# A graph layer's prologue on Trainium2: x loaded by columns on all 128 partitions in one transfer, and its rows made by turning it on TensorE

## The chip, the cores and the metric

The kernel runs on one core of one Trainium2 chip. The metric is the device time of one execution in microseconds, of which a run gives one value. The profile comes from one further execution on the same kind of core.

## The reference, cut to what matters

There are 5120 nodes with 64 features each. `x` is 5120 x 64, `adj` is 5120 x 5120, both float32.

```python
# layer 0 (nu = 2048 users, 3072 items)
u = par_u[0] * par_u[1] * (diag_u[:, None] * x[:nu] @ W_u) + x[:nu]
i = par_i[0] * par_i[1] * (diag_i[:, None] * x[nu:] @ W_i) + x[nu:]
e = concatenate([u, i])                    # 5120 x 64
h = adj @ (adj.T @ e)
x = layernorm(x + layernorm(h) * gamma + beta + x)
# layer 1: the last 100 neighbours of each row, weighted by halves
support = x @ weight
mask = adj != 0
rank = cumsum(mask, axis=1)
w = mask * where(rank > deg - k, 0.5 ** (deg - rank), 0)   # k = min(deg, 100)
x = layernorm(x + w @ support + bias)
```

The change touches only how `e` is computed and how `x` comes on chip. Everything from `adj.T @ e` on is the same.

## The kernel before

The nodes are cut into 40 blocks of 128 (in turned order: items are blocks 0 to 23, users are blocks 24 to 39). Five queues of instructions (SP for loads, TensorE, VectorE, ScalarE, GpSimd) run side by side and wait for one another on semaphores that are written by hand. The work has these stages:

- The prologue: `x` comes in twice. By columns, as `xT`, it is the stationary operand of the products `x @ W`; by rows, as `X`, it is added to them and is used again in the norms later. The items' columns lie on partitions 0 to 63, the users' on 64 to 127, each in a transfer of its own. SP issues, in this order: the weights `w0`, the two parts of `xT`, the per-node factors `nodes`, the four parameters `pars`, `X` (1280 KB), and then five tiles of the adjacency matrix (1280 KB each). One queue carries all of them in order.
- While these come in, TensorE runs `WARM` = 24 products of 512 columns whose results nobody reads, and then waits for `w0_in` and `xT_in`. Then it computes the 40 products `x @ W`, eight blocks to a bank, in five groups (`E_ORDER`), with `xw_made` counted up at the end of each. VectorE scales a group by `nodes` out of PSUM and adds `X` (two steps in `e_step`), and has `e` in `e_all`. GpSimd copies the first blocks of `e` into `e_now`, which is the stationary operand of the next stage.
- Stage A: 80 tiles of `adj` by rows, five slots in a ring (`A_RING`), each tile multiplied by a block of `e` into banks 0 to 4 (`tile_times_e`, one f32 product of 512 columns per 512 columns of the tile, even and odd ones on the two column halves of the array). Between them TensorE turns the masked and counted rows that VectorE makes of 48 of the tiles (`count_rows`, `turn_rows`), through banks 5 to 7. SP loads a tile into a slot when TensorE has used it and VectorE has masked it. The tiles are taken in a fixed order, and stage A begins on TensorE behind the last product of the prologue, since TensorE takes its instructions in order.
- Stage B and stage C: `h` by column tiles with the ranks made beside it, the first layer norm, then the weighted sum of layer 1 and the last norm. None of this is touched.

On VectorE the five groups of the prologue come first, then `count_rows` of the first tile. ScalarE has nothing to do in the prologue of this kernel but its table load; its first instruction of stage A waits for the first turned rows.

## Time and profile before

| | us |
|---|---|
| median of 3 runs | 700.14 |
| lowest, highest | 699.84, 704.21 |
| the profiled execution's own time | 699.65 |
| its span in the profile | 697.7 |
| mean granted TensorE clock in it | 0.988 of full speed |

Busy time in the span: TensorE 677.2 us (97%), VectorE 465.4 us (67%), ScalarE 379.8 us (54%), GpSimd 24.1 us (3%). The span is what the profiler sees from the first to the last instruction; the own time of an execution is 1.95 us longer. Times in rows count from the start of the span.

### The profile page before, as it was taken

The numbers are of one execution on the slowest core, as the hardware profiler recorded it, in microseconds if no ns is written. First come the engines' busy times: TensorE is split into PE (matmuls) and PEld (weight loads), VectorE is DVE, ScalarE is ACT, GpSimd is POOL, SyncE is SP. The second block draws the span as 40 slices with busy tenths as digits, with TensorE's granted clock in tenths as the row PEclk, the third lists the DMA queues.
The fourth block names the chain that finished last, engine by engine and source line by source line (L and its number), as shares of the span: only waits on it lengthen the run. The fifth ranks groups of instructions, "written<-read, shape, count | busy, mean of one in ns | idle before, by whom it ended". The sixth has DMA issues, their size and how long they took to land.

```text
span 697.7 us, 18843 instructions
## 1 busy us (share of the span) xinstructions
PE 677.2 (97%) x7680; PEld 362.7 (52%) x7680; DVE 465.4 (67%) x493; ACT 379.8 (54%) x671; POOL 24.1 (3%) x59
## 2 busy tenths in 40 slices
PE   8999999999999999799999999999999999999995
PEld 5545555555555455555655556444444444465552
DVE  2889999999999998423644546526337417568884
ACT  0166565665666665877777767522131322477773
POOL 2001010101001000000000000000000000000000
PEclk8799999999999999999999999999999999999999
DMA  8999999999999999699999999999999999635501
GB/s 279 393 415 380 423 414 425 403 426 404 410 407 403 423 400 422 246 312 353 334 358 333 363 334 352 376 398 376 385 417 424 414 391 377 256 124 200 176 1 76
DMA packets 35441, 240.78 MB, mean 345 GB/s; under 512 B 4032, under 2 KB 4288, under 8 KB 14528
## 3 DMA queue, kind: packets, MB, share of 16 engines
q1 hardware_dynamic: 29632, 226.95, 83.4%
q10 hardware_dynamic: 5760, 13.11, 4.7%
q8 instruction: 39, 0.64, 0.3%
q14 instruction: 10, 0.08, 0.0%
HBM read 225.63 MB, written 14.42 MB: 344 GB/s over the span
## 4 chain that ended last, share of the span: by engine, by line
PE 91%; DVE 4%; ACT 2%; issue 1%; DMA 1%; SPq 0%; ACTq 0%; DVEq 0%
PE psum L626 25%; PE psum L490 23%; PE psum L601 17%; PE psum L522 7%; PE psum L669 6%; PE psum L673 5%; PE psum L519 4%; PE psum L476 2%; DMA w_bytes<-x_cols 1%; PE psum L570 1%; DVE halves L917 1%; PE psum L579 1%; DVE halves L905 1%; DVE halves L1021 1%; ACT w_bytes L745 1%
## 5 line engine op out<-in xcount | busy, mean ns | idle before, releaser
L626 PE MATMUL psum<-adj,t 128*64 128x256 f32 (+1 forms) x1216 | 205.3, 447 | 1.2 <-ACT hT L794 1.2
L745 ACT ACTIVATE w_bytes<-psum,odd 128x512 f32 (+1 forms) x200 | 129.8, 686 | 111.1 <-PE psum L522 109.5
L490 PE MATMUL psum<-adj,e_now 128*64 128x512 f32 x640 | 170.5, 600 | 0.1
L917 DVE TENSOR_TENSOR_SCAN halves<-halves 128x1280 bf16<-128x1280 bf16 x48 | 137.0, 2854 | 1.7
L626 PEld LDWEIGHTS psum<-adj,t 128*64 128x64 f32 x1216 | 80.1, 137 | 62.6 <-issue 56.6
L601 PE MATMUL psum<-halves,hi_mid 128*64 128x512 bf16 x800 | 100.2, 380 | 1.6 <-DVE halves L1021 1.5
L1029 DVE TENSOR_SCALAR halves<-adj 128x2560 bf16<-128x2560 f32 x32 | 47.6, 1493 | 76.7 <-DMA adj<-adj_cols 52.4
L669 PE MATMUL psum<-halves,rest_w 128*64 128x256 bf16 x624 | 83.6, 285 | 1.6 <-issue 1.6
L673 PE MATMUL psum<-halves,rank_w 128*64 128x256 bf16 x640 | 85.1, 273 | 0.0
L522 PEld LDWEIGHTS psum<-big_ident,halves 128*64 128x64 bf16 x960 | 54.6, 110 | 24.6 <-issue 24.3
L519 PEld LDWEIGHTS psum<-minus_ident,halves 128*64 128x64 bf16 x960 | 55.3, 110 | 23.1 <-issue 20.5
L832 ACT ACTIVATE hi_mid<-psum 128x256 uint8<-128x256 f32 x160 | 52.9, 383 | 22.5 <-PE psum L673 22.2
L601 PEld LDWEIGHTS psum<-halves,hi_mid 128*64 128x64 bf16 x800 | 44.9, 110 | 37.9 <-issue 3.4
L669 PEld LDWEIGHTS psum<-halves,rest_w 128*64 128x64 bf16 x624 | 34.6, 106 | 57.0 <-ACT stage L832 17.6
L519 PE MATMUL psum<-minus_ident,halves 128*64 128x128 bf16 x960 | 63.6, 219 | 0.4 <-DVE halves L917 0.4
L832 ACT ACTIVATE stage<-psum 128x256 uint8<-128x256 f32 x160 | 52.9, 383 | 20.0 <-PE psum L673 19.7
L522 PE MATMUL psum<-big_ident,halves 128*64 128x128 bf16 x960 | 63.7, 219 | 0.0
L522 PEld LDWEIGHTS psum<-minus_ident,halves 128*64 128x64 bf16 x960 | 36.1, 110 | 44.2 <-issue 35.0
L984 DVE TENSOR_REDUCE norm<-psum 128x256 f32<-128x512 f32 x10 | 6.9, 690 | 77.2 <-PE psum L570 77.2
L601 PE MATMUL psum<-halves,low 128*64 128x512 bf16 (+1 forms) x480 | 56.9, 344 | 0.0
L905 DVE TENSOR_SCALAR halves<-adj 128x2560 bf16<-128x2560 f32 x32 | 47.4, 1481 | 13.2 <-PE psum L522 13.2
L490 PEld LDWEIGHTS psum<-adj,e_now 128*64 128x64 f32 x640 | 38.9, 139 | 27.8 <-issue 26.9
(86 smaller groups left out, 638.2 us busy)
## 6 DMA issues: line engine op xcount, KB each, us to landing
adj<-adj_cols SPq DMA_DIRECT2D x80, 1280.0 KB, 8.5
adj<-adj_rows SPq DMA_DIRECT2D x64, 1280.0 KB, 9.0
t<-adj_rows SPq DMA_DIRECT2D x16, 1280.0 KB, 9.3
adj<-w_spill SPq DMA_DIRECT2D x8, 1280.0 KB, 5.8
w_spill<-hi_mid ACTq DMA_DIRECT2D x16, 320.0 KB, 8.4
w_spill<-stage ACTq DMA_DIRECT2D x16, 320.0 KB, 8.7
adj<-row_spill SPq DMA_DIRECT2D x2, 1280.0 KB, 7.8
X<-x_rows SPq DMA_DIRECT2D x1, 1280.0 KB, 9.3
```

Of the source, the lines that this page charges most:

```text
L490: last = nc.tensor.matmul(bank(c // 2)[low_row:low_row + D, :], e_now[:, r, :], a_slot(j % A_RING)[:, k * CHUNK:(k + 1) * CHUNK], start=fi ...
L519: nc.tensor.matmul(to[lo:hi, :], halves[:, SCAN_0 + cols:SCAN_0 + cols + D], minus_ident[:, :], start=True, stop=False)
L522: last = nc.tensor.matmul(to[lo:hi, :], two[:, upper, cols:cols + D], (minus_ident if SINGLE[half] else big_ident)[:, :], start=SINGLE[hal ...
L601: last = nc.tensor.matmul(out_bank[upper * D:(upper + 1) * D, c0:c1], third(part, b), weights_of(place, b, c0, c1, resident), start=first ...
L626: last = nc.tensor.matmul(bank(H_BANK)[upper * D:(upper + 1) * D, c0:c1], t[:, UNIT * g + b, :], adj[:, g % RING, b * CHUNK + c0:b * CHUNK ...
L669: nc.tensor.matmul(to[lo:hi, :], rest_w[:, lo:hi], slot((g_ + 3) % RING)[:, at_:at_ + HALF], start=False, stop=False, skip_group_check=True)
L673: last = nc.tensor.matmul(to[lo:hi, :], rank_w[:, lo:hi], slot((g + 3) % RING)[:, at:at + HALF], start=False, stop=True, skip_group_check= ...
L745: nc.scalar.activation(to, bank(turn_bank(i, n, last_tile)), ACT.Relu, bias=odd[:, int(SINGLE[half]):int(SINGLE[half]) + 1])\
L832: nc.scalar.activation(stages[place][:, n * HALF:(n + 1) * HALF], bank(n % 2)[:, 0:HALF], ACT.Relu).then_inc(ranks_out, 1)
L905: nc.vector.tensor_scalar(two[:, :, cols].rearrange("p two (b k) -> p b two k", k=D), a_slot(j % A_RING).rearrange(by_two, two=2, k=D), 0. ...
L917: scanned = nc.vector.tensor_tensor_scan(scan, odds, evens, start, ALU.add, ALU.add)
L1029: nc.vector.tensor_scalar(slot((g + 3) % RING), adj[:, g % RING, :], 0.0, None, ALU.not_equal).then_inc(masks_made, 1)
```

## The change

- The host stacks the columns of the first 20 blocks of `x` over those of the last 20, so that `x_cols` is 128 x 2560 and comes in with one transfer of 1280 KB, the first that SP issues. The load of `X` by rows is gone.
- `W_i` and `W_u` (side by side, on both halves of the partitions), the per-node factors and the parameters are one array `small` of 128 x 172 floats; ScalarE issues its load ahead of its table load.
- The warm-up has 12 products instead of 24.
- The groups are four blocks of the lower and four of the upper half (`E_GROUP` = 4, five groups). For each of four places TensorE issues the product of the lower block (partitions 0 to 63), that of the upper block (partitions 64 to 127), and then the transposes of both, which give the rows of `x`. Products and transposes go to four different banks; even groups use banks 4 to 7, odd ones banks 0 to 3.
- ScalarE copies the transposes of each group from PSUM to `X` (512 floats per partition and group). VectorE scales the products as before and adds `X` after waiting for `X_copied`.
- From the third group on TensorE waits until VectorE has finished the group before the last. Stage A gets a wait on its first tile: the first half for the fourth group of `e` to be done (banks 0 to 3 free), the second for the scaling of the fifth (bank 4 free).

```diff
--- before.py
+++ after.py
@@ -144,17 +144,17 @@
 E_STEPS0 = 2
 
 
-E_GROUP = 8
-E_ORDER = (0, 3, 1, 4, 2)
+E_GROUP = 4
+E_GROUPS = BLOCKS // 2 // E_GROUP
 CONSTS_FIRST = 7
 CONSTS = 15
-WARM = 24
+WARM = 12
 NORM_STEPS = 20
 LAST_STEPS = 8
 
 
 def adjacency_layers(
-    nc, x_rows, x_cols, adj_rows, adj_cols, w_layer0, w_layer1, per_node, rows_rep, pars_rep, out
+    nc, x_cols, adj_rows, adj_cols, small, w_layer1, rows_rep, out
 ):
 
     row_spill = nc.dram_tensor("row_spill", [ROWS - SPILL_ROW, 2, P, WIDE // 4], F32, kind="Internal").ap()
@@ -187,15 +187,15 @@
         minus_ident = sb("minus_ident", [P, P], BF16)
         big_ident = sb("big_ident", [P, P], BF16)
         shift = sb("shift", [P, 1], BF16)
-        nodes = sb("nodes", [P, BLOCKS], F32)
         odd = sb("odd", [P, 2], F32)
-        pars = sb("pars", [P, 4], F32)
         par_prod = sb("par_prod", [P, 2], F32)
         w1 = sb("w1", [P, D], F32)
         eps = sb("eps", [P, 1], F32)
 
-        xT = w_bytes[:, 0:4 * (N - N_USERS)].bitcast(F32)
-        w0 = low[:, 0:2, :].rearrange("p four d -> p (four d)").bitcast(F32)
+        xT = w_bytes[:, 0:2 * N].bitcast(F32)
+
+        head = low[:, 0:6, :].rearrange("p six d -> p (six d)").bitcast(F32)
+        w0, nodes, pars = head[:, 0:2 * D], head[:, 2 * D:2 * D + BLOCKS], head[:, 2 * D + BLOCKS:2 * D + BLOCKS + 4]
 
         reps = e_now[:, 0:3, :]
 
@@ -230,14 +230,13 @@
 
         gamma, beta, bias = (reps[:, i, :].unsqueeze(1).to_broadcast([P, PER_CHUNK, D]) for i in range(3))
 
-        w0_in = sem("w0_in")
+        head_in = sem("head_in")
         xT_in = sem("xT_in")
-        nodes_in = sem("nodes_in")
-        X_in = sem("X_in")
         small_in = sem("small_in")
         adj_in = [sem(f"adj_in{s}") for s in range(A_RING)]
         consts_made = sem("consts_made")
         xw_made = sem("xw_made")
+        X_copied = sem("X_copied")
         pars_made = sem("pars_made")
         e_step = sem("e_step")
         e_staged = sem("e_staged")
@@ -273,6 +272,21 @@
         stored = sem("stored")
         block = ctx.enter_context(nc.Block())
 
+        def xw_bank(k, h):
+
+            return bank(4 * (1 - k % 2) + h)
+
+        def x_bank(k, h):
+            return bank(4 * (1 - k % 2) + 2 + h)
+
+        def both_halves(blocks, k):
+
+            return blocks[:, :, :].rearrange("p (h b) d -> p h b d", h=2)[:, :, E_GROUP * k:E_GROUP * (k + 1), :]
+
+        def both_banks(k, first):
+            return bank(4 * (1 - k % 2) + first, 2).rearrange("p (h c) -> p h c", h=2)[:, :, 0:E_GROUP * D].rearrange(
+                "p h (b d) -> p h b d", d=D)
+
         def chunk_rows(j):
             return X[:, bass.ds(j * PER_CHUNK, PER_CHUNK), :]
 
@@ -326,13 +340,7 @@
                 sp.dma_start(a_slot(s), source[bass.ds(at, TILE)].rearrange("(p c) -> p c", p=P))\
                     .then_inc(adj_in[s], 16)
 
-            sp.dma_start(w0, w_layer0).then_inc(w0_in, 16)
-            items = N - N_USERS
-            for low_row, c0, c1 in ((0, 0, items), (D, items, N)):
-                sp.dma_start(xT[low_row:low_row + D, 0:c1 - c0], x_cols[:, c0:c1]).then_inc(xT_in, 16)
-            for dst, src in ((nodes[:, :], per_node), (pars[:, :], pars_rep)):
-                sp.dma_start(dst, src).then_inc(nodes_in, 16)
-            sp.dma_start(X[:, :, :], x_rows).then_inc(X_in, 16)
+            sp.dma_start(xT, x_cols).then_inc(xT_in, 16)
             for s in range(A_RING):
                 load_tile(rows_flat, s * TILE, s)
 
@@ -443,9 +451,9 @@
 
             for r in range(BODY_ROWS):
 
-                pool.wait_ge(e_step, E_STEPS0 + 2 * (E_ORDER.index(row_of(0, r) // E_GROUP) + 1))
+                pool.wait_ge(e_step, E_STEPS0 + 2 * (row_of(0, r) % (BLOCKS // 2) // E_GROUP + 1))
                 nc.gpsimd.tensor_copy(e_now[:, r, :], e_all[:, row_of(0, r), :]).then_inc(e_staged, 1)
-            pool.wait_ge(e_step, E_STEPS0 + 2 * len(E_ORDER))
+            pool.wait_ge(e_step, E_STEPS0 + 2 * E_GROUPS)
             with pool.Fori(1, BODIES) as body:
                 for r in range(BODY_ROWS):
 
@@ -464,17 +472,21 @@
             for _ in range(WARM):
                 nc.tensor.matmul(bank(Z_BANK), minus_ident[:, :], shift[:, :].to_broadcast([P, CHUNK]),
                                  start=True, stop=True)
-            pe.wait_ge(w0_in, 16)
-            pe.wait_ge(xT_in, 16 * 2)
-            for i, group in enumerate(E_ORDER):
-                if i >= 3:
-
-                    pe.wait_ge(e_step, E_STEPS0 + 2 * (i - 3) + 1)
-                for b in range(E_GROUP * group, E_GROUP * (group + 1)):
-                    items = (N - N_USERS) // P
-                    low_row, at = (0, b * P) if b < items else (D, (b - items) * P)
-                    last = nc.tensor.matmul(bank(5 + i % 3)[:, b % E_GROUP * D:(b % E_GROUP + 1) * D],
-                                            xT[low_row:low_row + D, at:at + P], w0[low_row:low_row + D, :], start=True, stop=True)
+            pe.wait_ge(head_in, 16)
+            pe.wait_ge(xT_in, 16)
+            for k in range(E_GROUPS):
+                if k >= 2:
+
+                    pe.wait_ge(e_step, E_STEPS0 + 2 * (k - 1))
+                for q in range(E_GROUP):
+                    at = (E_GROUP * k + q) * P
+                    for h, (lo, hi) in enumerate(COLUMNS):
+                        w = COLUMNS[0 if BLOCKS // 2 * h + E_GROUP * k + q < (N - N_USERS) // P else 1]
+                        nc.tensor.matmul(xw_bank(k, h)[:, q * D:(q + 1) * D], xT[lo:hi, at:at + P],
+                                         w0[lo:hi, w[0]:w[1]], start=True, stop=True)
+                    for h, (lo, hi) in enumerate(COLUMNS):
+                        last = nc.tensor.transpose(x_bank(k, h)[:, q * D:(q + 1) * D], xT[lo:hi, at:at + P],
+                                                   ident[lo:hi, lo:hi])
                 last.then_inc(xw_made, 1)
 
 
@@ -483,6 +495,9 @@
                 if half == 0:
 
                     pe.wait_ge(e_staged, BODY_ROWS * body + r + 1)
+                if first and r == 0:
+
+                    pe.wait_ge(e_step, E_STEPS0 + 2 * (E_GROUPS - 1) + half)
                 pe.wait_ge(adj_in[j % A_RING], 16 * (2 * body + j // A_RING + 1))
                 for k in range(UNIT):
                     c = half * UNIT + k
@@ -506,7 +521,7 @@
                     pe.wait_ge(row_counts, m + 1)
                 if first and n == 0:
 
-                    pe.wait_ge(e_step, E_STEPS0 + 2 * len(E_ORDER))
+                    pe.wait_ge(e_step, E_STEPS0 + 2 * E_GROUPS)
                     pe.wait_ge(consts_made, CONSTS)
                 if not (first and n < 3):
 
@@ -720,7 +735,12 @@
         @block.scalar
         def _(act):
 
+            nc.scalar.dma_start(head[:, 0:2 * D + BLOCKS + 4], small).then_inc(head_in, 16)
             nc.scalar.preload_act_table_set("sqrt_and_others")
+
+            for k in range(E_GROUPS):
+                act.wait_ge(xw_made, k + 1)
+                nc.scalar.activation(both_halves(X, k), both_banks(k, 2), ACT.Copy).then_inc(X_copied, 1)
 
 
             row_flat = row_spill.rearrange("q h p c -> q h p c")
@@ -929,8 +949,8 @@
                                     (rest_w[:, :], -float(1 - h))):
                     nc.vector.memset(tile[h * D:(h + 1) * D, :], value).then_inc(halves_filled, 1)
 
-            dve.wait_ge(nodes_in, 16 * 2)
-            v4 = pars[:, :].rearrange("p (k two) -> p k two", two=2)
+            dve.wait_ge(head_in, 16)
+            v4 = pars.rearrange("p (k two) -> p k two", two=2)
             nc.vector.tensor_tensor(par_prod[:, :], v4[:, :, 0], v4[:, :, 1], ALU.mult).then_inc(pars_made, 1)
             dve.wait_ge(pars_made, 1)
             items = (N - N_USERS) // P
@@ -939,17 +959,15 @@
             nc.vector.tensor_scalar(nodes[:, items:BLOCKS], nodes[:, items:BLOCKS], par_prod[:, 0:1], None, ALU.mult)\
                 .then_inc(e_step, 1)
             dve.wait_ge(e_step, E_STEPS0)
-            for i, group in enumerate(E_ORDER):
-                blocks = slice(E_GROUP * group, E_GROUP * (group + 1))
-                dve.wait_ge(xw_made, i + 1)
-                nc.vector.tensor_tensor(
-                    e_all[:, blocks, :], bank(5 + i % 3).rearrange("p (b d) -> p b d", d=D),
-                    nodes[:, blocks].unsqueeze(2).to_broadcast([P, E_GROUP, D]), ALU.mult).then_inc(e_step, 1)
-                if i == 0:
-                    dve.wait_ge(X_in, 16)
-                dve.wait_ge(e_step, E_STEPS0 + 2 * i + 1)
-                nc.vector.tensor_tensor(e_all[:, blocks, :], e_all[:, blocks, :], X[:, blocks, :], ALU.add)\
-                    .then_inc(e_step, 1)
+            for k in range(E_GROUPS):
+                e_blocks = both_halves(e_all, k)
+                scale = nodes.rearrange("p (h b) -> p h b", h=2)[:, :, E_GROUP * k:E_GROUP * (k + 1)]
+                dve.wait_ge(xw_made, k + 1)
+                nc.vector.tensor_tensor(e_blocks, both_banks(k, 0),
+                                        scale.unsqueeze(3).to_broadcast([P, 2, E_GROUP, D]), ALU.mult).then_inc(e_step, 1)
+                dve.wait_ge(X_copied, k + 1)
+                dve.wait_ge(e_step, E_STEPS0 + 2 * k + 1)
+                nc.vector.tensor_tensor(e_blocks, e_blocks, both_halves(X, k), ALU.add).then_inc(e_step, 1)
 
             dve.wait_ge(consts_made, CONSTS_FIRST)
             count_rows(0, 0, 0)
@@ -1113,7 +1131,7 @@
                         last_norm(jc, 1)
 
 
-_INS = ["x_rows", "x_cols", "adj_rows", "adj_cols", "w_layer0", "w_layer1", "per_node", "rows_rep", "pars_rep"]
+_INS = ["x_cols", "adj_rows", "adj_cols", "small", "w_layer1", "rows_rep"]
 
 
 def kernel(x, adj, L0_gnn_W_u, L0_gnn_diag_u, L0_gnn_par_u, L0_gnn_W_i, L0_gnn_diag_i, L0_gnn_par_i,
@@ -1131,6 +1149,9 @@
     rows = np.stack([np.asarray(v) for v in (L0_gnn_ln_gamma, L0_gnn_ln_beta, L1_gnn_bias)])
     pars = np.concatenate([np.asarray(L0_gnn_par_u), np.asarray(L0_gnn_par_i)])
 
+    w0 = np.concatenate([np.asarray(L0_gnn_W_i), np.asarray(L0_gnn_W_u)], axis=1)
+    diag = np.concatenate([np.asarray(L0_gnn_diag_u), np.asarray(L0_gnn_diag_i)])[::-1][order].reshape(BLOCKS, P).T
+
     row_blocks = [SCANNED * body + r // 2 if r % 2 == 0 else ROWS + (BODY_ROWS - SCANNED) * body + r // 2
                   for body in range(BODIES) for r in range(BODY_ROWS)]
     by_rows = adj.reshape(BLOCKS, P, 2, WIDE)[row_blocks].transpose(0, 2, 1, 3).reshape(A_TILES, P, WIDE)
@@ -1138,15 +1159,12 @@
     cols = adj.reshape(CHUNKS, CHUNK, UNITS, UNIT, P)
     cols = np.concatenate([cols[RANKED:], cols[:RANKED]])
     arrays = {
-        "x_rows": x.reshape(BLOCKS, P, D).transpose(1, 0, 2),
-        "x_cols": x.T,
+        "x_cols": np.concatenate([x[:N // 2].T, x[N // 2:].T]),
         "adj_rows": by_rows,
         "adj_cols": cols.transpose(0, 2, 4, 3, 1).reshape(CHUNKS, UNITS, P, WIDE),
-        "w_layer0": np.concatenate([np.asarray(L0_gnn_W_i), np.asarray(L0_gnn_W_u)]),
+        "small": np.concatenate([np.concatenate([w0, w0]), diag, np.broadcast_to(pars, (P, 4))], axis=1),
         "w_layer1": np.concatenate([weight, weight], axis=0),
-        "per_node": np.concatenate([np.asarray(L0_gnn_diag_u), np.asarray(L0_gnn_diag_i)])[::-1][order].reshape(BLOCKS, P).T,
         "rows_rep": np.broadcast_to(rows, (P, 3, D)),
-        "pars_rep": np.broadcast_to(pars, (P, 4)),
     }
     arrays = {name: np.ascontiguousarray(a) for name, a in arrays.items()}
     nc = bacc.Bacc("TRN2", target_bir_lowering=False, num_devices=1)
```

## Rows read from the trace of the kernel before

**Rows 1.** The page of the profile: busy time by engine, and the chain that ended last.
```profile
PE 677.2 (97%) x7680; PEld 362.7 (52%) x7680; DVE 465.4 (67%) x493; ACT 379.8 (54%) x671; POOL 24.1 (3%) x59
...
PE 91%; DVE 4%; ACT 2%; issue 1%; DMA 1%; SPq 0%; ACTq 0%; DVEq 0%
```

**Rows 2.** The chain in order of time, first 32 us: start, duration, what.
```profile
0.82 0.40 SPq L329
...
1.27 0.56 SPq L332
1.89 8.28 DMA w_bytes<-x_cols
10.30 12.18 PE psum L476 x80
22.48 8.84 PE psum L490 x32
```

**Rows 3.** Stretches: busy time of each engine with instructions, TensorE's clock, DMA share, GB/s.
```profile
2.10:5.70 3.60, 3.60 (x9) 1.32 (x10) 0.00 (x0) 0.00 (x0) 1.95 (x8) 1.00 0.99 215
...
11.30:12.30 1.00, 1.00 (x15) 1.00 (x14) 0.00 (x0) 0.00 (x0) 0.00 (x0) 1.00 1.00 420
12.60:22.40 9.80, 9.80 (x58) 9.69 (x57) 5.32 (x8) 0.00 (x0) 1.00 (x5) 0.50 1.00 420
22.40:26.20 3.80, 3.80 (x11) 1.24 (x12) 3.61 (x4) 0.00 (x0) 0.00 (x0) 0.51 1.01 423
...
66.00:96.00 30.00, 29.87 (x426) 15.56 (x424) 28.23 (x16) 18.05 (x29) 2.99 (x5) 1.00 1.01 418
```

**Rows 4.** A DMA issue of the first 35 us: size, median us from issue to landing.
```profile
low<-w_layer SPq DMA_DIRECT2D x1, 32.0 KB, 1.7
```

**Rows 5.** Timeline, all engines, 0 to 31 us: start, duration, engine, line, operation, count, idle before.
```profile
2.08 7.13 PE L465 MATMUL psum<-shift,minus_ident 128*128 128x512 bf16 x24 [2.08 <-POOL minus_ident L412]
...
5.78 2.93 PEld L465 LDWEIGHTS psum<-shift,minus_ident 128*128 128x128 bf16 x14 [0.16 <-issue]
...
12.38 0.69 DVE L945 TENSOR_TENSOR hi_mid<-psum,nodes 128x512 f32<-128x512 f32 x1 [1.24 <-PE psum L476]
13.18 0.69 DVE L951 TENSOR_TENSOR hi_mid<-hi_mid,X 128x512 f32<-128x512 f32 x1
...
19.90 0.69 DVE L945 TENSOR_TENSOR hi_mid<-psum,nodes 128x512 f32<-128x512 f32 x1 [1.20 <-PE psum L476]
...
22.52 0.69 DVE L945 TENSOR_TENSOR hi_mid<-psum,nodes 128x512 f32<-128x512 f32 x1 [1.20 <-PE psum L476]
23.25 0.69 DVE L951 TENSOR_TENSOR hi_mid<-hi_mid,X 128x512 f32<-128x512 f32 x1
...
23.86 1.49 DVE L905 TENSOR_SCALAR halves<-adj 128x2560 bf16<-128x2560 f32 x1
...
25.38 2.82 DVE L917 TENSOR_TENSOR_SCAN halves<-halves 128x1280 bf16<-128x1280 bf16 x1
...
31.16 0.22 PE L519 MATMUL psum<-minus_ident,halves 128*64 128x128 bf16 x2
```

**Rows 6.** Single lines of TensorE: duration ns min/median/max, first and last start, operands.
```profile
L465 PE MATMUL psum<-shift,minus_ident x24: 378/379/634, 2.1 to 8.8; 128*128 128x512 bf16 x24
...
L476 PE MATMUL psum<-low,w_bytes x80: 272/418/472, 10.3 to 22.1; 64*128 64x64 f32 x80
...
L490 PE MATMUL psum<-adj,e_now x640: 592/592/1113, 22.4 to 274.4; 128*64 128x512 f32 x160
...
L558 PE MATMUL psum<-ident,hi_mid x20: 272/273/327, 281.7 to 284.0; 128*128 128x128 f32 x20
```

**Rows 7.** Timeline, a copy out of PSUM and transposes elsewhere.
```profile
281.04 2.55 ACT L764 ACTIVATE hi_mid<-psum 128x512 f32<-128x512 f32 x5
...
331.60 0.66 PE L570 MATMUL psum<-ident,hT 128*128 128x128 f32 x4
```

**Rows 8.** The chain in order of time, one step of stage A.
```profile
38.98 2.58 PE psum L490 x12
```

## The prediction

> **What bounds the kernel now.** First the page: TensorE is busy for 97% of the span and is 91% of the chain that ended last [rows 1]. So a microsecond of TensorE's order that is taken out counts in full, as long as nothing else is late behind it. Then the chain in order of time for the opening, because all of the change lies there [rows 2]: SP's first two issues, 8.28 us for the columns of x to land, then 80 records of the products x @ W (12.18 us), then stage A at 22.4. Then the same stretches with clock and DMA [rows 3]: the reader is to see that the queue moves only 215 GB/s while the 64-partition transfers run, though its share is full, and 420 later; and that TensorE's clock is at its lower level (0.50, 1.2 GHz) at least from 12.6 to 26.2, through most of the products and the first tiles of stage A. Last, stage A itself: TensorE is busy for 29.87 of 30 us, VectorE for 28.23, DMA share 1.01 [rows 3]. Three resources are close together there, TensorE ahead. The change shortens nothing behind the prologue, so what counts is how much earlier stage A starts, and whether VectorE and the tiles come forward as well.
>
> **When the products can start.** Before, x by columns was issued from 1.27 and landed at 10.16 [rows 2]. After, it is one transfer of 1280 KB, in form like a tile of adj. A small load issued at 0.82 lands after 1.7 us [rows 4], 1.3 MB at the 420 GB/s of [rows 3] take 3.1 us; landing at about 0.82 + 1.7 + 3.1 = 5.6. Bounds: at the slow rate of 215 GB/s it would be 6.1 us and 8.6. I take 5.6, since the load of X, on 128 partitions, fills the stretch from 11.3 to 12.3 and runs at 420. The small array (88 KB) goes over ScalarE's queue beside it, behind nothing; it is at worst as late as x, as 88 KB add 0.2 us at that rate.
>
> The warm-up: 24 products took 7.13 us from 2.08 [rows 5]. From 5.78 on 14 of their loads take 2.93 us, that is 0.21 each, and those before are twice as far apart. The twelve that go are fast ones: 12 x 0.21 = 2.6 us, the end moves from 9.2 to 6.6. So TensorE starts on x at 6.6, not at 10.3: 3.7 us, and x has 1 us to spare. In the bad case (8.6) 2.0 us of this are lost, partly hidden by VectorE's pace below.
>
> **What a group costs.** A product is two records (80 for 40 blocks), and at the lower clock VectorE gets a new group of 16 every 2.62 us (19.90 to 22.52) [rows 5]: 0.164 us a record. At the upper clock I take half, 0.082; the 15 records in 11.3 to 12.3 include about three begun before, each lasting 0.27, so some 12 starts in 1 us agree [rows 3, 6]. The first group needed 12.38 - 10.30 = 2.0 us for 16 records, 0.7 more than 16 x 0.082: a start-up that stays. After, a group has 16 product records and 8 transposes. That a transpose is one record is read from L558 (20 records for 20 transposes [rows 6]); its stationary operand is again 128 columns of x and its moving operand 64, so I price it like a product's record. Four transposes of 128 columns took 0.66 us, their last alone 0.27, so 0.13 each [rows 7]; half the columns can't cost more than that at the same clock, nor less than half of it, 0.065. If a transpose were two records after all, a group would have 32.
>
> So TensorE gets 120 records in place of 80. One behind the other, at the lower clock, that is 19.7 us. The question is whether upper and lower ones run side by side. The trace shows no operation on row halves next to each other; the nearest rows are the products of stage A, which alternate between column halves: 12 records of 512 columns in 2.58 us are 0.215 each [rows 8], as much as a bf16 product of the warm-up, though one of them is on record for 0.59 us and the bf16 one for 0.38 [rows 6], 0.21 more. So each seems to stream for twice as long, and two at once: overlap by column halves. I take full overlap for row halves too: 12 slots a group, 0.98 us at the upper clock and 1.97 at the lower. Bounds: no overlap (24 slots, 1.97 and 3.94).
>
> The Trainium skill, page "TensorE: Matmul & The Clock Gate", section "Part 3: Packing small matmuls — row/col tiling", says that products on different row groups run at once and that a weight load passes a running product only if its row group differs; no row here shows it, and the sum above would be the same by it. What speaks against the change is in its section "Part 2", on LDWEIGHTS: a load takes its columns divided by 1.2 ns, 107 ns for 128 columns, however many rows. By that rule 120 loads in line would take 12.8 us, stage A would start near 20, and the time would be 697.4 (a rival below); the 0.083 us a record at the upper clock [rows 3] don't agree with it, since each record has a load.
>
> **The clock.** It was full up to 12.3, 2 us into the products, and low from 12.6 on, through records that leave TensorE no idle time [rows 3]. The new stream is small products too, a third of them transposes. I take it that the clock holds until about 9.2 and is low from there on, and that stage A starts low again, as before, where its first 3.9 us were at 0.51 [rows 3]. That second part then cancels. (The same page, section "Part 4: PE-mode transpose", says that transposes don't raise the clock; the row shows only that products like these don't.)
>
> **The sum.** VectorE needs 12.38 to 13.87 for two steps, 1.49 us a group [rows 5], and now waits for ScalarE's copy of 512 floats too, 0.51 us [rows 7], which runs beside the 0.69 of the scaling: nothing, with 0.2 us of cover. Group 0: 6.6 + 0.7 + 1.0 = 8.3 on TensorE, 9.85 on VectorE. Group 1 is done at about 9.4 and by VectorE at 11.35. Group 2 waits for VectorE's group 0 (the new wait): 9.85 to 11.8. Group 3: 13.8. Group 4: 15.75, and its wait for group 2 (VectorE 12.2 to 13.7, with 0.4 for the last product to drain) is just met. Stage A waits for VectorE's group 3, 14.15 to 15.65: met by 0.1. Behind that wait stands all of stage A on TensorE, so a late VectorE would move the end one for one. The second half of the tile waits for the scaling of group 4, 16.8, and is reached at 15.8 + 2.15 at the soonest: nothing. Start of stage A: 15.8 in place of 22.4, 6.6 us earlier.
>
> Is anything else late? Tiles: X's 1280 KB are gone, x lands at 5.6, so the first tile is there at 8.7, then one every 3.1 us, the fifth at 21; the first half-speed tile alone takes TensorE over 4 us. VectorE: its last addition ended at 23.94 and will end at 17.6, 6.3 earlier, and then `count_rows` follows; the first turn came at 31.16, with mask and scan (23.86 to 28.20 [rows 5]) long done, 3 us of cover. GpSimd's copies need groups 0 and 1 only. SP issues the reloads when TensorE releases slots (tile by tile), and moves with it. So 6.6 us go out of the chain: 699.65 - 6.6 = 693.05 against the profiled execution; the median, 700.14, is 0.5 above that, and I say 693.0.
>
> **Rivals.**
> *The clock holds through the prologue.* For it: row halves side by side fill more of the array. Then VectorE's 1.49 us a group is the limit, the waits for it bind, and stage A waits for group 3: 8.35 + 4 x 1.49 = 14.3, and its first 3.8 us run at full speed, 1.9 us saved. 8.1 + 1.9 = 10.0: 689.7. Against it: 0.50 throughout 12.60 to 22.40 [rows 3].
> *Half the overlap:* the loads hide, the streams don't. The record then costs what 64 columns of a transpose cost in a row, 0.065 and 0.13 [rows 7]: group 0 at 8.9, group 1 at 11.7, then 3.1 each, 21.0: 1.4 us, 698.3. That the weight loads go in line whichever half they are for is the same case by another cause: no overlap finer than a load, a record between 0.065 and 0.164. (The page's 107 ns a load is this one, with its 697.4.) With transposes as two records and full overlap it is 16 slots, 18.5 and 695.7. And the change may not do what it says: with x no faster on 128 partitions and there at 8.6, almost all groups run at the lower clock, stage A starts at 19.1, 696.4. All of these lie between forecast and no change.
> *No overlap:* slower than before. Some 23 records fit in before the clock falls, 97 x 0.164 = 15.9 us follow: stage A starts at 25.1, 2.7 us late, 702.4, since the 40 transposes (6.6 us at the lower clock) cost more than warm-up and transfer give back. It decides from a slot cost at which five groups take over 15.8 us. Still worse would be a drain at each change of row half: 80 changes at 0.42 us [rows 6] and 40 records make 40 us, stage A at 47, 724.
>
> **Chances.** Forecast, 691.5 to 694.8 by itself: 0.48. Clock holds, 689 to 691.5: 0.15. Between, 694.8 to 698.8: 0.18. No overlap, about 702: 0.16. Drain: 0.03. The range takes in the first three, 689.3 to 698.8, and leaves out 0.19. One per cent, which is what a measurement of this kernel tells from nothing, is 7.0 us, so the line at 693.1 cuts through the forecast: half of its 0.48 and a little less, with the 0.15 and some for drift, make 0.39 faster; no change is 0.58, slower 0.03 (only the drain case is over 1%).
>
> **What would show it.** Right: the last x transfer landed by 6, 24 records a group ending about 2 us apart at the lower clock, overlapping starts of upper and lower ones, the first adj product at 15 to 16.5, stage A to the end unchanged in length. Wrong: a group spacing near 3.9 us (no overlap), VectorE's steps back to back with TensorE idle (clock held), or an opening 6.6 us shorter that stage A gives back, which would mean that VectorE or DMA, not TensorE, paces it.

## The result: 691.3 us, 1.4% faster, and the profile after

| | before | after |
|---|---|---|
| median us | 700.26 (4 runs) | 691.28 (4 runs, 689.72 to 692.38) |
| profiled execution's own time | 699.65 | 691.40 |
| ratio, 95% interval | | 0.986, 0.9825 to 0.9894 |
| beside other kernels later (6 runs) | 700.46 | 691.23, ratio 0.9868 (0.9842 to 0.9895) |

Two executions, one of e2 (1000 us) and one of e3 (2456 us), lie far outside all others and are left out of the medians and ratios below.

The time lies in the range and 1.7 us under the forecast. But it isn't the forecast's case that came: it is the first rival, the clock that holds. First the opening of the changed kernel as a timeline, in the columns of [rows 5].

```profile
0.82 0.41 ACTq L738 DMA_DIRECT2D low<-small  x1
0.82 0.38 SPq L343 DMA_DIRECT2D w_bytes<-x_cols  x1
...
2.09 5.30 PE L473 MATMUL psum<-shift,minus_ident 128*128 128x512 bf16 x12 [2.09 <-POOL minus_ident L420]
...
6.76 0.16 DVE L954 TENSOR_TENSOR par_prod<-low 128x2 f32<-128x2 f32 x1 [5.07 <-DMA low<-small]
...
7.59 0.23 PE L488 MATMUL psum<-ident,w_bytes 64*128 64x64 f32 x2
7.59 0.31 PEld L485 LDWEIGHTS psum<-low,w_bytes 64*128 64x128 f32 x4
...
7.88 0.23 PE L488 MATMUL psum<-ident,w_bytes 64*128 64x64 f32 x2
...
8.79 0.69 DVE L966 TENSOR_TENSOR hi_mid<-psum,low 128x512 f32<-128x512 f32 x1 [1.47 <-PE psum L488]
...
10.34 0.44 PE L485 MATMUL psum<-low,w_bytes 64*128 64x64 f32 x4 [0.51 <-DVE hi_mid L970]
...
14.72 7.09 PE L505 MATMUL psum<-adj,e_now 128*64 128x512 f32 x32
```

The two products (four records) and two transposes of one place follow those of the last after 0.285 us (the L488 rows are the first two of a chain of such steps). Six records one behind the other would have taken 0.49 us at the 0.082 us of the prediction; e1 below shows that upper and lower ones run side by side. TensorE stands still for 0.51 us before 10.34, until VectorE has finished a group, and stage A begins at 14.72 instead of 22.41. Its 32 first records take 7.09 us, against 8.84 in [rows 2].

The same stretches as in [rows 3], with the columns of those: the load of x, the first two groups, the other three, the first tiles, and a piece at the start of stage B.

```profile
3.00:6.00 3.00, 3.00 (x9) 1.07 (x8) 0.00 (x0) 0.00 (x0) 1.27 (x5) 1.00 1.07 439
7.40:9.80 2.40, 2.40 (x48) 2.29 (x48) 0.90 (x2) 0.60 (x1) 0.00 (x0) 1.00 1.06 448
9.80:14.60 4.80, 4.07 (x74) 3.67 (x72) 4.43 (x7) 1.80 (x3) 1.01 (x5) 1.00 1.00 425
14.80:20.00 5.20, 5.20 (x26) 2.12 (x28) 5.06 (x4) 0.47 (x1) 0.57 (x1) 1.00 0.99 413
276.80:280.40 3.60, 3.49 (x32) 3.00 (x34) 0.00 (x0) 1.88 (x5) 0.00 (x0) 0.53 0.19 73
```

The queue moves 439 GB/s while x comes in, not 215. The clock is 1.00 from the products of the prologue on and through the first tiles (in the first row, which lies in the warm-up, the column can't be relied on; see e6). In 9.80 to 14.60 VectorE is busy for 4.43 of 4.80 us and TensorE for 4.07: VectorE sets the pace. The last row is a loss: 0.53 at the start of stage B, where the kernel before had 1.00.

To see where the gain stays, one needs a mark late in the kernel. GpSimd's last copy of a block of e (start, duration, engine, line) is a good one, and the starts of h's transposes (duration min/median/max, first and last start). Before:

```profile
244.16 0.27 POOL L453 COPY e_now<-hi_mid 128x64 f32 x1 [5.63 <-PE psum L490]
...
L570 PE MATMUL psum<-ident,hT x40: 272/273/329, 331.6 to 599.5; 128*128 128x128 f32 x40
```

After:

```profile
234.63 0.27 POOL L461 COPY e_now<-hi_mid 128x64 f32 x1 [5.63 <-PE psum L505]
...
L585 PE MATMUL psum<-ident,hT x40: 272/273/329, 323.6 to 591.2; 128*128 128x128 f32 x40
```

At the last copy the changed kernel is 9.53 us ahead (7.7 from the start of stage A, 1.8 from first tiles at full clock). At the first transpose of h it is 8.0 ahead, at the end 8.25. Of the 1.5 us between the first two marks, 1.4 go at the start of stage B, where the clock is low (see e8, e11 and e12), and 0.1 at the end of stage A.

### The profile page after: what moved, and what is told of

It is laid out like the page before. It is cut to its first block, busy times and chain, and to the rows that moved or that the text cites. A ratio compares the mean times of both kernels' runs of the same rounds, so it can differ in the third digit from the quotient of the medians.

```text
span 689.4 us, 18905 instructions
## 1 busy us (share of the span) xinstructions
PE 669.9 (97%) x7708; PEld 358.2 (52%) x7708; DVE 465.1 (67%) x493; ACT 382.3 (55%) x676; POOL 25.3 (4%) x59
## 4 chain that ended last, share of the span: by engine, by line
PE 89%; DVE 5%; ACT 2%; DMA 2%; issue 2%; POOL 0%; ACTq 0%; DVEq 0%; SPq 0%; POOLq 0%
PE psum L641 25%; PE psum L505 21%; PE psum L616 17%; PE psum L537 7%; PE psum L684 6%; PE psum L688 5%; PE psum L534 4%; DMA adj<-adj_rows 2%; DVE halves L925 1%; PE psum L585 1%; DVE halves L937 1%; PE psum L473 1%; PE psum L594 1%; DVE halves L1039 1%; ACT w_bytes L765 1%
## 5 line engine op out<-in xcount | busy, mean ns | idle before, releaser
L852 ACT ACTIVATE stage<-psum 128x256 uint8<-128x256 f32 x160 | 52.7, 381 | 20.1 <-PE psum L688 19.8
```

What stands on the lines that cost most here:

```text
L852: nc.scalar.activation(stages[place][:, n * HALF:(n + 1) * HALF], bank(n % 2)[:, 0:HALF], ACT.Relu).then_inc(ranks_out, 1)
```

## The experiments

Each kernel is told by its time, its ratio to the kernel before on the same chip, and two marks from its profile: start of stage A on TensorE and GpSimd's last copy ("last copy"). The marks repeat better than the time: the last copy is at 234.63 and 234.72 in the two profiles of the changed kernel, and at 234.32 in e8, which has the same prologue but whose clock rose sooner in the warm-up. So differences under 0.4 us at a mark say nothing. Single times of the changed kernel lie between 689.35 and 693.18. Each mark comes from one profile.

| run | us | ratio (95%) | stage A | last copy |
|---|---|---|---|---|
| before | 699.65 (profiled) | 1 | 22.4 | 244.16 |
| changed | 691.28 | 0.986 (0.9825 to 0.9894) | 14.7 | 234.63 |
| e1, halves in turn | 698.31 | 0.9969 (0.995 to 0.9988) | 21.6 | 243.19 |
| e2, two transfers | 697.61 | 0.9962 (0.9941 to 0.9984) | 20.6 | 241.41 |
| e3, rows loaded | 692.82 | 0.9888 (0.9836 to 0.9941) | 15.6 | 237.24 |
| e4, before, gap closed | 698.79 | 0.9992 (0.9968 to 1.0017) | 19.8 | 241.32 |
| e5, 24 warm-up products | 692.12 | 0.99 (0.9863 to 0.9936) | 17.3 | 237.24 |
| e6, 4 of them | 694.83 | 0.9932 (0.99 to 0.9964) | 17.9 | 239.46 |
| e7, by need | 690.79 | 0.9871 (0.983 to 0.9911) | 13.6 | 234.64 |
| e8, clock held later | 688.91 | 0.9852 (0.9816 to 0.9887) | 14.3 | 234.32 |
| e9, additions on GpSimd | 690.61 | 0.986 (0.983 to 0.9889) | 12.9 | 234.33 |
| e10, rows loaded, scale first | 693.47 | 0.99 (0.9868 to 0.9931) | 13.2 | 237.28 |
| e11, changed again | 691.23 | 0.9868 (0.9842 to 0.9895) | 14.8 | 234.72 |
| e12, e9 and e8 together | 689.64 | 0.9853 (0.983 to 0.9876) | 13.0 | 234.52 |

### Side by side or one after the other (e1)

```diff
-for q in range(E_GROUP):
-    for h, (lo, hi) in enumerate(COLUMNS):
-        ...
+for h, (lo, hi) in enumerate(COLUMNS):
+    for q in range(E_GROUP):
+        ...
```

> The changed kernel, but in each group all eight records-pairs of the lower half come first and those of the upper half behind them, so neighbours are on the same row half; the work, the banks and the waits are the same. If upper and lower ones overlap in the changed kernel (six records in 0.285 us there), six take about 0.49 us here, a group 1.97 us instead of 1.15, and stage A starts about 3 us later than 14.7. On the clock two theories. Gap theory (the clock of the kernel before fell because TensorE stood idle 1.1 us ahead of the products): it holds here too, stage A at 17.5 to 18, time 694 to 695. Density theory (it held because upper and lower ones fill the array together): it falls within the prologue, groups then take up to 3.9 us, stage A at 20 to 24 and its first tiles slow, time 697 to 702. Rival to overlap (no overlap in the changed kernel, just the higher clock): nothing changes, 691.3.

The order alone costs 7.0 us (8.6 at the last copy). VectorE's steps of the third to fifth group start 3.11 us apart:

```profile
15.45 0.69 DVE L965 TENSOR_TENSOR hi_mid<-psum,low 128x512 f32<-128x512 f32 x1 [2.41 <-PE psum L487]
...
18.56 0.69 DVE L965 TENSOR_TENSOR hi_mid<-psum,low 128x512 f32<-128x512 f32 x1 [1.62 <-PE psum L487]
...
21.67 0.69 DVE L965 TENSOR_TENSOR hi_mid<-psum,low 128x512 f32<-128x512 f32 x1 [1.62 <-PE psum L487]
```

```profile
8.00:11.00 3.00, 3.00 (x43) 3.00 (x42) 0.97 (x2) 0.60 (x1) 0.00 (x0) 1.00 1.01 427
12.00:21.40 9.40, 9.40 (x71) 9.40 (x70) 3.70 (x6) 1.34 (x3) 0.77 (x4) 0.50 0.99 415
```

The second fence is stretches of the same profile: the clock is 1.00 up to 11 and 0.50 from 12 (it fell at about 11.4), although TensorE had not stood idle. So the gap theory fails for this stream: it fell without a gap, where the same records in the other order had held it. That this isn't one execution's chance is seen in the mean granted clock: 0.984 to 0.991 in all ten executions of e1, 0.994 to 0.998 in all ten of the changed kernel.

How large the overlap is has to be read within a half. Here are TensorE's records in the third group, at the low clock:

```profile
12.06 0.63 PE L485 MATMUL psum<-low,w_bytes 64*128 64x64 f32 x2
12.48 0.31 PE L487 MATMUL psum<-ident,w_bytes 64*128 64x64 f32 x1
12.59 0.63 PE L485 MATMUL psum<-low,w_bytes 64*128 64x64 f32 x2
13.02 0.31 PE L487 MATMUL psum<-ident,w_bytes 64*128 64x64 f32 x1
13.02 0.73 PE L485 MATMUL psum<-low,w_bytes 64*128 64x64 f32 x4
13.50 0.36 PE L487 MATMUL psum<-ident,w_bytes 64*128 64x64 f32 x2
13.61 0.63 PE L485 MATMUL psum<-low,w_bytes 64*128 64x64 f32 x2
```

One place on one half, three records, takes 0.53 us (12.06 to 12.59). In the next run, at the same clock, a place on both halves, six records, takes 0.53 us as well (a group of four places 2.13). So the overlap is a full factor of 2. A group of e1 takes 3.11 us and not 4.27 because at each change of half (13.02, x4) the last place of one half and the first of the other still run in a pair: six steps a group instead of eight. "Nothing changes" is out.

### x in two transfers (e2)

```diff
-sp.dma_start(xT, x_cols).then_inc(xT_in, 16)
+for lo, hi in COLUMNS:
+    sp.dma_start(xT[lo:hi, :], x_cols[lo:hi, :]).then_inc(xT_in, 16)
...
-pe.wait_ge(xT_in, 16)
+pe.wait_ge(xT_in, 16 * 2)
```

> The changed kernel with x by columns in two transfers of 64 partitions each, as before the change, 640 KB each. If 64 partitions move at half the rate (215 GB/s), x lands at about 8.7 instead of 6.5, and TensorE stands idle for about 1.3 us behind the warm-up. Gap theory: the clock then falls near 12 and stage A starts at 17 to 19 with slow first tiles, time 695 to 698. Density theory: the clock holds, stage A starts at about 16, time 692.6. Rival (the rate before was low for another reason, the strided rows of 12 KB and 8 KB): x lands as in the changed kernel, 691.3.

The chain in order of time, then stretches:

```profile
1.46 8.17 DMA w_bytes<-x_cols
9.76 0.69 PE psum L486 x4
```

```profile
3.00:9.00 6.00, 3.44 (x11) 1.09 (x9) 0.37 (x2) 0.00 (x0) 1.25 (x5) 0.98 0.96 218
9.80:20.60 10.80, 10.80 (x120) 10.71 (x120) 5.54 (x8) 2.39 (x4) 1.00 (x5) 0.50 1.01 424
```

Half the partitions, half the rate: 218 GB/s, x there at 9.63, 3.1 us later than after the change. The rows of x are contiguous here, so it wasn't the strided rows. TensorE stood idle for over 3 us, the clock fell, and the dense stream that holds it didn't raise it in 10.8 us. Cost at the last copy: 6.8 us. Of these 2.4 are the later start of the products (9.76 instead of 7.32, since the warm-up had hidden part of the transfer); the rest goes with the low clock. Stage A began at 20.6, later than the 17 to 19 of the gap theory, which had the clock fall only near 12.

### Rows loaded instead of turned (e3)

```diff
+sp.dma_start(X[:, :, :], x_rows).then_inc(X_in, 16)
...
-last = nc.tensor.transpose(x_bank(k, h)[...], xT[lo:hi, at:at + P], ident[lo:hi, lo:hi])
-nc.scalar.activation(both_halves(X, k), both_banks(k, 2), ACT.Copy).then_inc(X_copied, 1)
...
-dve.wait_ge(X_copied, k + 1)
+if k == 0:
+    dve.wait_ge(X_in, 16)
```

> The changed kernel with x by rows loaded by SP right behind x by columns (1280 KB) and no transposes and no copies on ScalarE: 16 records a group instead of 24. The pace is set by VectorE's 1.47 us a group in both, so I expect the same start of stage A to within 0.5 us (X lands near 9.7, one VectorE step late, so 15.0 to 15.5) and 691 to 692.5. If TensorE's 24 records were the limit, it would be 1 to 2 us faster. If the missing transposes matter for the clock (less in the array), it falls and the time is 694 to 697. The tiles come 3.1 us later, the first at about 13, which stage A should not feel.

X landed at 10.0; TensorE was busy for 0.36 of the 2 us from 9 to 11, and the clock fell at about 12.3. Stage A began 0.9 us late with slow tiles, which none of the expected cases had; 2.6 us at the last copy. The run doesn't separate the pause from the load; e10 does.

### The kernel before without its gap (e4)

```diff
-WARM = 24
+WARM = 30
```

> The kernel before with 30 warm-up products instead of 24, so that they reach past the landing of x at 10.2 and TensorE has no idle time ahead of the 80 records. Gap theory: the clock holds through the products, they take 6.6 us instead of 12.2, stage A starts at about 17.5 and its first tiles are at full speed, time 693 to 694. Density theory: the clock falls at about 12.5 to 13 all the same, stage A starts 0 to 0.6 us later than before, time 700 to 701.

```profile
15.00:16.00 1.00, 1.00 (x15) 1.00 0.98 410
16.00:17.00 1.00, 1.00 (x12) 0.63 1.07 451
17.00:18.00 1.00, 1.00 (x8) 0.50 0.97 410
```

(Stretches with TensorE's busy time and instructions, its clock, DMA share, GB/s.) Neither: in this profile the clock stayed at 1.00 until 16 without the gap (it had fallen by 12.6 [rows 3]) and then fell within the stream of single products. The profile is 2.8 us earlier at the last copy; the time's ratio (0.9992) doesn't show it. The ten executions of e4 have mean clocks from 0.984 to 0.993 and took 696.4 to 702.7 us, so the clock probably fell sooner in some of them. That the gap has a part in when the clock falls rests on this one profile; that it doesn't decide whether it falls is shown.

### How long the warm-up must be (e5, e6)

```diff
-WARM = 12
+WARM = 24      # e5
+WARM = 4       # e6
```

> The changed kernel with the 24 warm-up products of the kernel before. Twelve more at the upper clock are 12 x 0.21 = 2.6 us, all on the path, since x is there at 6.5. Stage A starts at 14.7 + 2.6 = 17.3 if, as after, the stream of both halves holds the clock; time 694. If the warm-up sets the clock's fate instead (24 products hold it for longer, as they did before the change up to 12.5), nothing differs, since it does not fall either way. If the start of the prologue were hidden behind VectorE's pace, it would cost less than 2.6.

> The changed kernel with 4 warm-up products: TensorE ends them at 3.9 and stands idle until x and the small array are there at about 6.7, the clock at its lower level. If a dense stream of both halves is enough to raise the clock as well as to hold it, the clock rises 3 to 4 us into the products, stage A starts at about 16 and the time is 692.5. If it only holds what big products have raised, as the run with two transfers suggests (24 records in 2.13 us at the lower clock and no rise), groups take 2.13 us, stage A starts at about 18 with slow first tiles, time 696.

e5: 2.6 us at both marks, as expected (the median, 692.1, is under the 694 I named; the ratio is 0.4% above the changed kernel's, 2.8 us). e6: 4.8 us at the last copy. Its four warm-up products ran at the low clock, about 0.43 us apart, so here the clock had never risen. Its 120 records take 10.7 us, TensorE never idle, with matmuls on record at 0.417 to 0.469 us as at the low clock, though the row says 1.00:

```profile
7.10:17.80 10.70, 10.70 (x120) 10.66 (x120) 5.98 (x11) 2.39 (x4) 1.01 (x5) 1.00 1.01 428
```

Here the clock column misleads. Ahead of a profile's first change of the clock it says 1.00; the warm-up's 0.43 us a product in all profiles says otherwise. Where there was no change yet, read the clock from durations.

### What bounds the prologue now (e7, e9, e10)

The lines that matter. The order of VectorE's steps shown is e7's. In e9 the additions of groups 1 to 4 are not in it. In e10, which has e3's load of X and neither transposes nor copies, it begins with the scaling of groups 0 and 1, and TensorE waits for scalings only.

```diff
+BY_NEED = (("scale", 0), ("add", 0), ("scale", 1), ("scale", 2), ("scale", 3), ("add", 1), ("scale", 4), ("add", 2),
+           ("add", 3), ("add", 4))                      # VectorE's order
-pe.wait_ge(e_step, E_STEPS0 + 2 * (k - 1))
+pe.wait_ge(e_step, e_done("scale", k - 2))
+pe.wait_ge(X_copied, k - 1)
-nc.vector.tensor_tensor(e_blocks, e_blocks, both_halves(X, k), ALU.add)
+nc.gpsimd.tensor_tensor(e_blocks, e_blocks, both_halves(X, k), ALU.add)   # e9: groups 1 to 4
```

> The changed kernel with VectorE's ten steps in another order (scale 0, add 0, scale 1, 2, 3, add 1, scale 4, add 2, 3, 4) and TensorE's waits for just what frees its banks: the scaling and ScalarE's copy of the group before the last, not the addition. In the changed kernel TensorE's groups start 1.4 to 1.5 us apart and take 1.15, so VectorE paces them. If that pace is the bound of the prologue, stage A starts at 13.0 to 13.4 instead of 14.7, and 0.4 of the gain may be lost at the first turned row, since VectorE's masks start no earlier: 690 to 690.5. Rival (VectorE's later steps hold stage A back): the first turned row comes at the same time as before, 691.3.

Stage A began at 13.6, 1.1 us sooner, and all of it was gone by 31.4; the last copy is at 234.64. The chain of e7 in order of time names who took it:

```profile
16.28 1.42 DVE halves L933
17.72 2.83 DVE halves L945
20.54 1.40 DVE halves L933
21.96 2.90 DVE halves L945
24.88 1.50 DVE halves L951
```

These are VectorE's masks and scans, which can't start before its ten steps are done.

> The kernel with the steps by need, and the additions of groups 1 to 4 on GpSimd instead of VectorE. In the run by need the chain went over VectorE from 15.7 to 26.4 us (last additions, masks and scans of the first tiles), so its 1.1 us at the start of stage A were lost by 31.4. With four additions of 0.6 to 0.7 us gone from VectorE its first mask starts at about 14.5 instead of 16.2, and the gain stays: the copy for the fourth block of the second body at 30.2 instead of 31.4, time 690.2 against 691.3. Rival (GpSimd's addition is slow or slows VectorE down): add 1 is late for the second block of e (needed 4.3 us into stage A), time 691 or more.

VectorE's first mask came at 13.61. Stage A began at 12.9, the copy I named at 31.05 (expected 30.2), the last copy is 0.3 us earlier. But in this profile the clock rose within the warm-up and the first group started at 6.8 instead of 7.3. In e8, with the changed kernel's prologue, it did too, and the last copy is as early (234.32). So a gain by GpSimd's additions isn't shown. GpSimd's additions took 1.27 us for the first and 2.5 on average for the other three, and VectorE's first scan and second mask beside them 3.77 and 2.49 instead of 2.82 and 1.47. But the chain names another resource, the tiles:

```profile
2.88 17.49 DMA adj<-adj_rows
```

> x by rows loaded instead of turned, as in the run with rows loaded, but with VectorE's steps by need (scale 0 and 1 ahead of add 0) and TensorE waiting for scalings only, so that it doesn't stand still until X lands at 10. If what made that run 1.5 us slower than the changed kernel was the pause and the clock that fell behind it, and not the load as such, the clock holds, stage A starts at 13 to 13.5 (first tile at 13.1), VectorE's first mask at about 15.8, and the time is 691: then turning instead of loading is worth nothing by itself. Rival (products alone, without the transposes, don't hold the clock): it falls at about 12, stage A starts with slow tiles, 692.5. Rival (the tiles, 3.1 us later, are now late): waits for the DMA in the first five tiles, 693.

The clock held in the profiled execution: products alone, side by side, can be enough, their durations 0.272 at the median. (Two of the four executions have a mean clock of 0.992, as e3's three have with 0.991 to 0.993, and two have 0.996; whether it held in all four is open.) Stage A began at 13.2, but its first tiles then waited for the DMA one by one, 3.1 us apart:

```profile
16.31 2.76 PE L509 MATMUL psum<-adj,e_now 128*64 128x512 f32 x10 [0.34 <-DMA adj<-adj_rows]
19.39 2.76 PE L509 MATMUL psum<-adj,e_now 128*64 128x512 f32 x10 [0.32 <-DMA adj<-adj_rows]
23.38 0.64 PE L509 MATMUL psum<-adj,e_now 128*64 128x512 f32 x1 [1.23 <-DMA adj<-adj_rows]
```

The last copy is at 237.28, 2.6 us behind e7 and the changed kernel. So turning x instead of loading it is worth 2.6 us at this mark as the prologue stands, by 1280 KB less ahead of the first tile, not by anything in the prologue itself. The times point the same way (693.5 against 691.2 for e11 beside it), but their intervals overlap. e3, which lost the clock as well, has its last copy at 237.24: behind late tiles the fallen clock cost nothing more.

### The low clock at the start of stage B (e8, e11, e12)

```diff
+pe.wait_ge(row_bytes, TURNS * (SCAN_TILES - 1))
+for _ in range(BUSY):                                    # BUSY = 8
+    nc.tensor.matmul(bank(Z_BANK), minus_ident[:, :], shift[:, :].to_broadcast([P, CHUNK]), start=True, stop=True)
 pe.wait_ge(t_made, CHUNKS // 2)
-pe.wait_ge(row_bytes, TURNS * (SCAN_TILES - 1))
```

The edit also moves one wait of TensorE ahead of the products. e11 is the changed kernel unaltered, e12 is e9 with this edit.

> The changed kernel with 8 big products whose results nobody reads, between stage A and stage B, where TensorE waits 2.2 us for ScalarE's copies of t and where its clock was 0.50 from about 277.5 to 280.3 in the changed kernel (1.00 in the kernel before, at the same place of the work). If that fall is why 1.4 us of the 9.4 us by which stage A ended sooner were lost by the end, those are back: 690. Rival (the loss is a wait for the DMA, which the chain names with 12.8 us near there): no gain, 691.3. Within the spread of the runs, so I judge by the start of stage B's steps and the clock in the profile.

> The changed kernel once more, as it is, beside the others on the same chip: 691.3 again, stage A at 14.2 to 14.7 with the clock held in the prologue. If the 1.4 us lost to a low clock at the start of stage B in its first profile were a matter of where the clock's changes happened to fall, this profile may be without it (then stage B's first product comes 7.9 us after the last of stage A, not 8.3).

> The additions on GpSimd and the steps by need, with the 8 big products between stage A and stage B as well. If both help, 688.5 to 689.5, 1.5% under the kernel before and 2 us under the changed one. If the fall of the clock there is rare anyway (three other profiles had none without these products), the products give nothing and it is as the run with the additions on GpSimd.

Both profiles of the changed kernel have the low clock (0.53 above, 0.50 from 277.5 to 280.5 in e11) and need 54.2 and 54.3 us from the last product of stage A to the first transpose of h. e8 and e12, with the extra products, have 1.00 there and need 52.6 and 52.5. But e5, e7 and e9, without them, need 52.7 to 52.8 as well, and so do the kernel before, e2, e3, e4 and e6. e1 and e10 have the low clock there too and need 54.2. So the low clock costs about 1.4 us, and it comes in some profiles and not in others. What decides it, and whether the extra products prevent it, is not shown. e12 took 689.6 (688.5 to 689.5 expected), 1.6 us under e11 beside it, with intervals that overlap.

## Why the prediction came out as it did

*What bounds the kernel* held: the chain is TensorE, the opening counts in full, and the 9.53 us gained were all still there at stage A's last copy.

*Start of the products.* Forecast 6.6, measured 7.3. x landed at 6.5, not 5.6 (5.7 us from issue, beside the small array, which took 5.9). The warm-up ended late, at 7.4: all twelve products lasted 0.61 to 0.63 us, low clock, where the kernel before had turned to 0.21 us a product at 5.78. I took the moment of that turn from one execution as fixed.

*Overlap.* Right, and of the full size forecast: six records on both halves take as long as three on one (e1 and e2 at the low clock, 0.53 us). The price of a slot was off. In line on one half at the low clock a product's record takes 0.213 us and a transpose's 0.107; I had 0.164 for both, so a group takes 2.13 us at the low clock (forecast 1.97) and 1.14 at the upper (0.98). The 0.164 was an average over a stream that overlaps already: in the kernel before, records within a group start 0.213 us apart (14.27 to 16.19), and where a group meets the next, on the other half, they start in pairs. So "the trace shows no operation on row halves next to each other" was a misreading of the trace.

The Trainium skill, page "TensorE: Matmul & The Clock Gate", section "Part 3: Packing small matmuls — row/col tiling", has different row groups run at once, and the trace agrees, with a factor of 2 for two halves. The same page of the Trainium skill, section "Part 2: What happens when you issue a matmul", has a load take its columns divided by 1.2 ns, which for 128 columns is an estimate of 107 ns. At the low clock that agrees with the 0.107 us of a transpose with its load on one half; at the upper clock it doesn't, since six loads go by in 0.285 us on both halves and three on one (e1).

*The clock* is the step that failed. I read 0.50 throughout 12.6 to 22.4 [rows 3] as "products like these don't hold the clock". Those were products on one row half behind a gap. Two halves side by side hold it with pauses of at most 0.75 us (the profiles of the changed kernel, e5 and e7 to e12), though not behind e3's pause of 1.6 us; one half at a time doesn't, gap or no gap (e1, e4). And I missed that holding and raising differ: the same dense stream at the low clock stays there (e2, e6). To the clock holding I gave 0.15.

*The sum.* The case that came was priced at 10.0 us: VectorE's pace of 1.49 (measured 1.47 on average from 8.79 to 14.68), stage A at 14.3 (14.72, since the start was late), 1.9 us from fast tiles (1.75). What it lacked are 1.4 us given back at stage B. No term had them, and nothing in the prologue told of them. So it is partly luck that the time came within 1.7 us of 693.0: the forecast's own case (the clock low from 9.2, stage A at 15.8) didn't come, and the loss at stage B brought the other case nearer to it. By the line of one per cent the change is faster, to which I gave 0.39, against 0.58 for no change.

*Late next.* "3 us of cover" for VectorE and tiles "every 3.1 us, the fifth at 21" were reckoned for slow first tiles. At full speed the margin was about nothing for VectorE (e7: 1.1 us sooner, none kept), and the tiles were close behind (e9's chain; e10, where they came 3.1 us later, lost 2.6).

*Rivals.* "Half the overlap" (698.3) and "no overlap" (702.4) are refuted for the changed kernel; e1, which overlaps only at the changes of half, took 698.3. "x no faster" is what e2 shows: 697.6, with the fallen clock, not 696.4.

## What to carry to other kernels

A stage that starts sooner is worth that much only until the next resource: move it by a microsecond more and look at a mark far behind it (here e7, e9 and e10 found VectorE and the tiles right behind TensorE). Small products on 64 rows should alternate row halves, for their pace and because it can hold the clock. They should follow on the warm-up without a long pause (3.3 us idle lost the clock in e2), and the warm-up must last until the clock has risen (e6). Put a load on all 128 partitions. Drop a load that stands ahead of a saturated queue if its data can be made on chip, even at some cost.

## What the runs showed of the hardware that was not expected

- TensorE's clock stayed at its upper level through 7 us of 64-row products and transposes in pairs, with pauses of 0.5 us for VectorE (the changed kernel, 7.3 to 14.5). It fell from 1.00 to 0.50 within streams of the same products on one half at a time, without idle time (e1 at 11.4, e4 at 16.3). The paired stream didn't lift it within 10.8 us (e2, and e6 with 10.7).
- A place of two products and two transposes on the two row halves, six records, takes 0.285 us at the upper clock and 0.53 at the lower. One half alone takes as long for its three records (0.285 and 0.53 in e1).
- Loads on 64 partitions moved 215 GB/s (before) and 218 (e2) with a full queue, on 128 partitions 439 (changed).
- VectorE's mask of 2560 columns took 2.49 us beside GpSimd's additions of 512 floats a partition, 1.47 otherwise; its scan of 1280 took 3.77, otherwise 2.83 (e9 and e7).
